# Values as stationary blocks in the last six attention layers

### What is the reference?

```python
def local_attention(q, k, v):            # one of six layers
    bq = q.reshape(b, h, nw, 32, d)
    bk2, bv2 = look(k), look(v)          # window before + own window: 64 keys
    sim = einsum('bhwie,bhwje->bhwij', bq, bk2) * 8.0
    sim = where(mask, -finfo.max, sim)
    attn = softmax(sim, -1)
    return einsum('bhwij,bhwje->bhwie', attn, bv2)

# full attention (rope), once, 16 heads of width 8
scores = einsum('bhqd,bhkd->bhqk', q, k) / sqrt(8)
ctx = einsum('bhqk,bhkd->bhqd', softmax(scores), v)
out = ctx @ W_out + b_out + X

# the layers
for i in range(6):
    x = attn_layer(shift_tokens(x), ...) + x
    x = ffn_layer(shift_tokens(x), ...) + x
```

### What does the change do?

Local attention, all six layers:

- VectorE divides the probabilities by their sums before the product, and turns them in 32x32 blocks from SBUF to SBUF. TensorE's transposes before and after the product and ScalarE's copy of the turned probabilities are gone.
- The product has the values stationary (32 rows by 64 columns) and 32 columns of probabilities moving, once for the keys of the window before and once for its own, added in PSUM. Its result is the output turned already.
- Values are projected once, all in the preparation; ScalarE copies whole tiles, and DMAs write a second copy shifted by 32 rows.

Rope attention, beside the last four:

- ScalarE divides the probabilities, VectorE turns them in 32x32 blocks. One product per 32-key block serves the four heads and all eight units, at the end of the block, and the output projection follows there at once; the separate output block after the last layer is gone. The split into bf16 halves is gone.
- The rope values are projected in blocks of 32 tokens, in two halves, both inside the feed-forward.

```diff
@@ class Local
+    def moves(self):
+        found = []
+        for i, (at, n) in enumerate(self.tiles):
+            more = self.projected[i][1] > n
+            found.append((i, slice(0, n if more else n - 32), i, slice(32, n + 32 if more else n)))
+            if not more:
+                found.append((i, slice(n - 32, n), i + 1, slice(0, 32)))
+        return found
+    def weigh(self, k, pe, i):
+        for pair in range(PAIRS):
+            for half in range(2):
+                v = (self.before, self.own)[half]
+                for j in range(self.tiles[i][1] // 32):
+                    for p in range(2):
+                        rows = slice(32 * j, 32 * j + 32)
+                        ins = pe.matmul(k.bank[64 * p:64 * p + 64, 4 + j, 32 * pair:32 * pair + 32], v[rows, i, p, DH * pair:DH * pair + DH],
+                                        self.pt[rows, i % 2, 4 * pair + 2 * p + half, :], start=half == 0, stop=half == 1)
+        return ins
+    def total(self, dve, own, i):
+        rows = self.tiles[i][1]
+        own.link(dve.tensor_reduce(self.sum[0:rows, i, :], self.flat(i), AX.X, ALU.add))
+        own.link(dve.reciprocal(self.sum[0:rows, i, :], self.sum[0:rows, i, :]))
+        return dve.tensor_tensor(self.flat(i), self.flat(i), self.sum[0:rows, i, :].unsqueeze(2).to_broadcast([rows, 2 * PAIRS, 64]), ALU.mult)
+    def turn(self, dve, i):
+        rows = self.tiles[i][1]
+        return dve.transpose(self.pt[0:rows, i % 2, :, :], self.p[0:rows, i, :, :, :].rearrange("p a b (c d) -> p (a b c) d", d=32))
+    def keep(self, k, act, i):
+        at, rows = self.tiles[i]
+        n = rows // 32
+        return act.copy(self.o[:, :, at:at + rows].rearrange("p a (j q) -> p j a q", q=32), k.bank[:, 4:4 + n, 0:32 * PAIRS].rearrange("p j (a q) -> p j a q", q=32))
@@ window_attention: vector
             first(0)
-            copy_values(ahead)
+            first(1)
             shift(0)
-            first(1)
-            copy_values(behind)
-            total(0)
-            shift(1)
             for i in range(TI):
                 if i + 2 < TI:
                     first(i + 2)
                 if i + 1 < TI:
-                    total(i + 1)
-                if i + 2 < TI:
-                    shift(i + 2)
-                divide(i)
+                    shift(i + 1)
+                total(i)
+                if i:
+                    turn(i - 1)
+            turn(TI - 1)
@@ class Rope
+    def project_values(self, pe, half):
         V = self.heads * self.dh
-        for i in range(T // P):
-            ins = pe.matmul(self.k.bank[:, 6, V * i:V * i + V], self.lx[:, P * i:P * i + P], self.wt[:, 4 * P:4 * P + V], start=True, stop=True)
+        if half:
+            pe.wait_ge(self.S["vc"], 1)
+        for i in range(16):
+            at = 512 * half + 32 * i
+            for r in range(4):
+                ins = pe.matmul(self.k.bank[32 * r:32 * r + 32, 6, V * i:V * i + V], self.lx[:, at:at + 32], self.wt[:, 4 * P:4 * P + V], start=True, stop=True)
+    def weigh(self, pe):
+        KB = T // 32
+        pe.wait_ge(self.S["turned"], len(self.units))
+        for n in range(0, KB, 4):
+            for c in range(4):
+                for r in range(4):
+                    rows, cols = slice(32 * r, 32 * r + 32), slice(32 * c, 32 * c + 32)
+                    ins = pe.matmul(self.k.bank[cols, 4 + r, 0:OWN], self.v[rows, n + c, :], self.pt[rows, n + c, :, :].rearrange("p a b -> p (a b)"),
+                                    start=n == 0, stop=n == KB - 4)
@@ window_and_rope: tensor
             for u in range(U):
-                rope.turn(pe, u, 0)
-                rope.turn(pe, u, 1)
+                if u in FIRST:
+                    scores(FIRST[u])
                 if u + 1 < U:
                     rope.scores(pe, u + 1)
-                i, at = step(u)
-                (turn, weigh, back)[at](i)
-                if at == 0 and i + 1 < TI:
-                    scores(i + 1)
-                rope.weigh(pe, u)
+                if u in WEIGH:
+                    weigh(WEIGH[u])
             pe.wait_ge(A["o"], TI - 1)
-            output(0, last)
-            back(TI - 1)
+            m.output(k, pe, wo, 1, 0, last).then_inc(A["out"], 1)
             pe.wait_ge(A["o"], TI)
-            output(last, m.width)
+            m.output(k, pe, wo, 1, last, m.width).then_inc(A["out"], 1)
+            rope.weigh(pe)
+            rope.product(pe, 0)
@@ window_and_rope: vector
             for u in range(U):
-                rope.low_half(dve, u, 0)
-                rope.low_half(dve, u, 1)
+                if u in FIRST:
+                    first(FIRST[u])
+                rope.invert(dve, u)
                 if u + 1 < U:
                     rope.greatest(dve, u + 1)
...
+                rope.turn(dve, u)
+                if u in SHIFT:
+                    shift(SHIFT[u])
+                if u in TOTAL:
+                    total(TOTAL[u])
+                if u in TURN:
+                    turn(TURN[u])
@@ window_and_rope: scalar
             for u in range(U):
-                rope.high_half(act, u, 0)
-                rope.high_half(act, u, 1)
...
+                rope.divide(act, u)
                 if u + 1 < U:
                     rope.exponent(act, u + 1)
...
+                if u in EXP:
+                    exp(EXP[u])
+                if u in KEEP:
+                    keep(KEEP[u])
+            rope.keep(act)
@@ window_layer: preparation
-            EARLY = 9
+            PRODUCTS = 2 * len(m.projected)
...
-                low, high = starts[e // 2]
...
+                at, size = m.projected[e // 2]
+                return pe.matmul(psum[0:size, :], sh[:, first + at:first + at + size], wv[:, e % 2, :], start=True, stop=True)
@@ gated_layer: tensor
                 if rope:
-                    rope.project_values(pe)
+                    rope.project_values(pe, 0)
...
+                if rope:
+                    rope.project_values(pe, 1)
                 for o in range(DI3):
                     rows = min(P, DI - P * o)
                     pe.wait_ge(R["h"], o + 1)
```

More of the change, by code:

```diff
@@ L499 @@
 class Local:
-    STEPS = ("scores", "read", "masked", "shifted", "exp", "turned", "pt", "pv", "ov", "back", "o", "dve", "values", "vcopied", "vcopied_too", "out", "stored")
+    STEPS = ("scores", "read", "masked", "shifted", "exp", "divided", "turned", "pv", "o", "dve", "values", "out", "stored")
     def __init__(self, k, ctx, name, win, rows, sems):
@@ L511, in __init__ @@
         width = self.width
+        TI = len(rows)
+        self.projected = [(at, n + 32 if i + 1 == TI and n < P else n) for i, (at, n) in enumerate(self.tiles)]
+        if rows[-1] == P:
+            self.projected.append((width, 32))
         self.q = k.sb(ctx, name + "_q", [P, PAIRS, width])
         self.k = k.sb(ctx, name + "_k", [P, PAIRS, self.halo + width])
-        self.v = k.sb(ctx, name + "_v", [P, self.nw + self.nw % 2, PAIRS * DH])
-        self.p = k.sb(ctx, name + "_p", [P, 2, PAIRS, 2, 64])
@@ new lines, in move_values, with scores @@
+    def move_values(self, sp):
+        for i, to, j, of in self.moves():
+            sp.dma_start(self.own[to, i, :, :].rearrange("p a b -> p (a b)"), self.before[of, j, :, :].rearrange("p a b -> p (a b)")).then_inc(self.S["values"], 16)
+    def scores(self, k, pe, i, first):
+        at, rows = self.tiles[i]
+        W = self.win
+        for pair in range(PAIRS):
+            for j in range(rows // W):
+                for p in range(2):
+                    r = slice(64 * p, 64 * p + 64)
+                    ins = pe.matmul(k.bank[W * j:W * j + W, first + p, 64 * pair:64 * pair + 64],
+                                    self.q[r, pair, at + W * j:at + W * j + W],
+                                    self.k[r, pair, at + W * j:at + W * j + 64], start=True, stop=True)
+        return ins
@@ new lines, in output, with flat, first @@
+    def output(self, k, pe, wo, bank, of, to):
+        for pair in range(PAIRS):
+            ins = pe.matmul(k.bank[:, bank, of:to], wo[:, pair, :], self.o[:, pair, of:to], start=pair == 0, stop=pair == PAIRS - 1)
+        return ins
+    def flat(self, i):
+        return self.p[0:self.tiles[i][1], i, :, :, :].rearrange("p a b c -> p (a b) c")
+    def first(self, k, dve, i, bank, scale):
+        rows = self.tiles[i][1]
+        wide = scale.rearrange("p (a b) -> p a b", b=2).unsqueeze(3).to_broadcast([rows, PAIRS, 2, 64])
+        return dve.tensor_tensor(self.p[0:rows, i, :, :, :], k.bank[0:rows, bank:bank + 2, :].rearrange("p b (a c) -> p a b c", c=64), wide, ALU.mult)
@@ L529, in window_attention, with _ @@
+def window_attention(k, m, wo, store, qscale, mask, load):
+    nc, S = k.nc, m.S
     TI = len(m.tiles)
     last = m.tiles[-1][0]
-    def uppers(n):
-        return sum(halves(e)[1] is not None for e in late[:n])
-    ahead, behind = range(min(4, len(late))), range(4, len(late))
     with nc.Block() as block:
+        @block.sync
+        def _(sp):
```

(106 more changed lines are left out.)

378 lines of the change are left out of this document (95 added, 283 removed).

### What does the profiler show before the change?

How to read it: one execution, slowest core, us unless ns; L and a number is a source line. 1 busy time by engine, 2 the same in 40 slices (tenths; PEclk the granted TensorE clock), 3 DMA queues, 4 the chain that set the end, 5 groups by cost and what they waited for, 6 DMA issues and landing times. The chain is left out here.

```text
span 1666.1 us, 42217 instructions; the slowest of 8 cores (1638.0 to 1666.1 us)
## 1 busy us (share of the span) xinstructions
PE 1370.9 (82%) x18146; PEld 809.5 (49%) x18146; DVE 1081.5 (65%) x1505; ACT 705.8 (42%) x1231; POOL 244.0 (15%) x216
## 2 busy tenths in 40 slices
PE   7999999757989989976587787778789788788785
PEld 3445489633555555554233632642563463365364
DVE  4824466448899889964657637647657666675664
ACT  4433355415555555534233333324445345344343
POOL 0001203300000100010004204203112201211310
PEclk9998999868999999996778988979899999799888
DMA  7001145213333332304013113103102202201300
GB/s 241 1 1 55 32 128 156 66 53 68 72 71 71 71 71 54 67 4 129 1 24 82 41 32 80 40 13 93 47 15 61 72 2 55 84 2 35 98 2 17
DMA packets 78987, 95.90 MB, mean 58 GB/s; under 512 B 11008, under 2 KB 65040, under 8 KB 77392
## 3 DMA queue, kind: packets, MB, share of 16 engines
q1 hardware_dynamic: 76432, 84.91, 19.4%
q0 software_dynamic: 2368, 8.29, 1.7%
HBM read 48.34 MB, written 5.24 MB: 32 GB/s over the span
## 5 line engine op out<-in xcount | busy, mean ns | idle before, releaser
L1707 DVE TENSOR_REDUCE l2a_top<-banks 128x1 f32<-128x1024 f32 x128 | 154.1, 1204 | 40.4 <-PE banks L1644 24.5
L1644 PE MATMUL banks<-l2a_k,l2a_q 64*128 64x512 f32 x512 | 144.6, 656 | 27.0 <-ACT g_branch L1746 11.7
L1676 PEld LDWEIGHTS banks<-l2a_pt,l2a_v 32*64 32x64 f32 x8192 | 121.8, 131 | 62.6 <-issue 61.0
L1676 PE MATMUL banks<-l2a_pt,l2a_v 32*64 32x128 f32 x8192 | 139.5, 276 | 12.4 <-issue 10.9
L1746 ACT ACTIVATE g_branch<-banks,l2a_top 128x1024 f32<-128x1024 f32 x64 | 71.4, 1115 | 86.6 <-DVE l2a_top L1707 86.6
L1746 ACT ACTIVATE s_branch<-banks,l2a_top 128x1024 f32<-128x1024 f32 x64 | 71.3, 1114 | 79.1 <-DVE l2a_top L1707 79.1
L2638 PE MATMUL banks<-l3f_sh,l3f_wq 128*128 128x448 f32 (+6 forms) x192 | 85.9, 530 | 13.3 <-PEq L2789 6.4
L2627 PE MATMUL banks<-l3f_sq,l3f_heads 128*16 128x448 f32 (+6 forms) x192 | 80.9, 507 | 10.9 <-ACT l3f_sq L2608 10.9
L2685 POOL TENSOR_TENSOR l3f_k<-l3f_k,l3f_part 128x480 f32<-128x480 f32 (+5 forms) x48 | 50.4, 1049 | 244.8 <-DVE l3f_part L2710 244.8
L1644 PEld LDWEIGHTS banks<-l2a_k,l2a_q 64*128 64x128 f32 x512 | 42.4, 191 | 84.8 <-ACT s_branch L1746 34.2
L1929 PE MATMUL banks<-l3a_k,l3a_q 128*128 128x512 f32 x128 | 70.7, 681 | 14.7 <-PEq L2588 14.7
(11 more groups left out here) (430 smaller groups left out, 2825.5 us busy)
## 6 DMA issues: line engine op xcount, KB each, us to landing
l2a_v<-l2a_ot SPq DMA_DIRECT2D x128, 128.0 KB, 3.2
l3f_wq<-in_l3f_wqk SPq DMA_DIRECT2D x7, 1024.0 KB, 5.1
moe_ew<-in_moe_experts SPq DMA_DIRECT2D x16, 386.0 KB, 5.1
l2a_q<-l2a_q SPq DMA_DIRECT2D x16, 256.0 KB, 3.7
l3f_wv<-in_l3f_wv SPq DMA_DIRECT2D x7, 512.0 KB, 5.7
l3f_wo<-in_l3f_wo SPq DMA_DIRECT2D x7, 512.0 KB, 3.7
l3f_rot<-l3f_straight SPq DMA_DIRECT2D x32, 112.0 KB, 2.3
l3f_rot<-l3f_straight SPq DMA_DIRECT2D x32, 104.0 KB, 2.2
```

The lines of the kernel that those rows point to most:

```text
L1644: ins = pe.matmul(k.bank[:, first + c, :], b.q[r, h ^ c, P * qi:P * qi + P], b.k[r, h, :], start=True, stop=True)
L1676: ins = pe.matmul(k.bank[DH * h:DH * h + DH, 4 + r, 0:P], b.v[rows, n, DH * h:DH * h + DH], pt[rows, m % 2, h, n, :, :].rearrange("p a b - ...
L1707: dve.tensor_reduce(top[:, u % 4:u % 4 + 1], both(banks(("unit", u))), AX.X, ALU.max, negate=True).then_inc(S["top"], 1)
```

### What were the times without the change?

| what | value |
|---|---|
| median time of 3 runs | 1667.29 us |
| time of the profiled execution | 1667.87 us |
| its span on the slowest core | 1666.1 us |
| TensorE matmul busy | 1370.9 us (82%) |
| VectorE busy | 1081.5 us (65%) |
| ScalarE busy | 705.8 us (42%) |
| GpSimd busy | 244.0 us (15%) |
| mean granted TensorE clock on the slowest core | 0.908 |

### What happened to the run time?

Run time went up by 2.6%.

| | before | after |
|---|---|---|
| timed executions, median | 1674.45 us of 4 (1667.04 to 1682.01) | 1724.59 us of 4 (1716.37 to 1781.77) |
| ratio | | 1.0255, 95% interval 1.0141 to 1.0370 |
| profiled execution, span of the slowest core | 1666.1 us | 1718.9 us |
| granted clock of that core, mean | 0.908 | 0.847 |

The ratios, and the medians from here on, leave out executions in which one die of the chip was disturbed; the changed kernel's median is then 1716.4 us. By these medians the change is a loss of some 42 us, and of 53 us between the two profiled executions.

The account below looks back on a forecast made before the run. No engine alone was taken to bound the last six layers, but chains of short steps between TensorE, VectorE and ScalarE. Terms -11, -9, -4, +20 and +8 summed to +4 us: 1671 us, 1643 to 1695 in 8 of 10 cases.

Parts of the forecast that it names:

- Preparations shorter by 11 us: Preparations of the last six layers, bound by TensorE: twelve fewer value products at about 1 us each, -11 us.
- The end without the separate rope output block: After the last layer: the separate rope output block goes, -4 us.
- The first two layers end 9 us earlier: First two layers: TensorE turns go, VectorE gains a 1.2 us turn a tile; each ends about 4.5 us earlier, -9.
- The rope block ends 5 us later each, 20 in all: Four rope layers: three local products chained with the rope units, then a serial output tail; +5 us each, +20.
- A record of the local product at 18.5 ns: Local product of a tile: 256 records at an earlier stage's 18.5 ns give 4.7 us, 1.5 more than before.
- Feed-forward 8 us longer: Rope values in small blocks add about 3 us to a feed-forward, the dropped bf16 split returns 1: +8 us.
- The other side, about 1692 us: Strongest way to a clearly slower end: 25 ns records, low-clock rope scores, rope blocks 10 to 12 us later; over 1% slower, 0.29.

### Why was the prediction wrong?

The forecast was 1671 us, 4 us above the kernel before; the change cost some 42 us. The main cause of the outcome: the changed kernel gives TensorE twice as many small local products (4416 records in place of 2208) and puts the rope product with its copy, projection and addition behind the store of each of the four rope blocks, where the next stage waits for them. With half of the local products left out the kernel took 1672.2 us instead of 1716.4, with the rope tail left out 1676.1, with both left out 1635.3; the kernel before took 1663.3 to 1674.5 in the sessions of these runs. In the kernel before, each local product issued twice alone costs 50 us (1713.2). TensorE's fall to 1.2 GHz inside and behind the products is a smaller part: in a kernel whose TensorE gaps were filled with unused work, giving the products 128 columns kept the clock up there (0.903 in the mean against 0.875) and took 18.5 us off. These parts overlap: ahead of the rope stores the loss of 18.1 us went with half of the products (272.6 us for the four blocks against 286.2 before the change), and it went with the clock kept up too (286.5).

- **Preparations shorter by 11 us:** right. They lost 9.0 us. The end without the separate rope output block: predicted 4 us without a row to show it, measured 2.4.
- **The first two layers end 9 us earlier, since only the turns to and from TensorE go: wrong, they end 11.3 us later.** The prediction saw that the end waits for TensorE's output. It priced a local product at 4.7 us, 1.5 more than before, but put none of that into these two layers, which have four products each. Those of 256 records took 5.6 to 6.0 us, and the whole output, 9.21 us in the first layer, followed the last product; before, 5.0 us of it ran ahead of the last tile's turn and copy, and only 2.0 us came last.
- **The rope block ends 5 us later each, 20 in all, with 4.7 us for a product and 1.9 for rope scores: the mechanism, a serial chain, was right, the size was not.** This is the step that failed most. It is about 53 us in all: 18.1 ahead of the stores and 34.8 behind them. In the third layer the chain from VectorE's first local turn (1215.84) to the add's end (1265.4) is 49.6 us, where 37 were counted. Of the 12.6 us, three products gave 2.2 (5.7, 5.5 and 5.1 against 4.7) and two sets of rope scores in the chain 3.3 (3.27 and 3.78 against 1.9). The largest part is the end of the chain. The steps that the prediction priced ahead of it (a turn 1.2, three products 14.1, two rounds of scores, maximum, exponential and copy 10.8) leave 10.9 us of the 37 for the output, the rope product at 4.7, its copy, projection and addition together. They took 17.8, 6.9 more: the output 8.0, as the whole of it stands on the path, at a granted clock of 0.67 in the mean, the rope product 6.0, the rest 3.8.
- **A record of the local product at 18.5 ns, the mean of a product of an earlier stage:** wrong both ways. In the third layer 178 to 187 records came 14 ns apart, and then TensorE paused for 1.1 to 1.6 us in the middle of a product, with nothing shown to wait for. With half of the products left out, those of 128 records had no such gap and took 2.04 us. The mean held neither number. The Trainium skill, page "TensorEngine Tiling (Array Packing)", section "Instruction Overhead", says that a matmul of very few columns takes no less time than one of about 60, and warns against tiling a dimension that is already small. The runs agree as far as they go: with 128 columns in place of 32 a product of the third layer took 5.5 us against 5.5 for the same one, so its columns did not set its length.
- **Feed-forward 8 us longer:** wrong in the good direction. Without the rope tail the feed-forwards of the rope layers are 1.9 us shorter than before, together; the 3 us that the prediction gave to the rope values in small blocks do not show there. The rope preparation ahead of the third layer rose by 2.9 us, for which the prediction had no term.
- **The other side, about 1692 us by records of 25 ns and rope scores at the low clock:** the low clock came (0.50 through a product and the scores behind it), the 25 ns did not (14 ns and a pause instead), and the time went beyond it. That sum too had no term for a loss in the first two layers, nor for an output of 8 us on the path.

What the pause inside a long product waits for, the profile does not name, but its DMA rows point to it. The stretch from 1230 to 1234 us of the changed kernel, which holds the pause from 1232.49 to 1233.91, in 40 slices of 0.1 us:

```profile
DMA  0000000000007000000000000000000000000000
q8 instruction: 1, 0.02, 1.9%
```

One packet of the queue that the profile calls "instruction" begins between 1231.2 and 1231.3; 1.9% of 16 engines' 4 us are 1.2 us, so it landed near 1232.45, some 1.4 us ahead of the pause's end. In 17 of the 20 local products of the last six layers such a pause of over 0.4 us comes after 102 to 199 records, 24 us together, and each of them ends 1.3 to 1.5 us after a packet of this queue has landed; the one pause in the local products of the kernel before (1.20 us) does so too. At the upper clock and with 128 columns the pauses stay (1.32 us in one), with half of the records they are gone. So TensorE most likely waits there for its own instructions, of which the changed kernel has more (168 packets on that queue in place of 143). No run changed the loading alone, so this is read from the times and not proved.

Still open is also what the tail and the products would cost in another place: no run moved the rope product to where other work runs beside it, or the local products out of the chain.

### What carries over to other kernels?

Count instructions as well as columns: two operands exchanged so that products have half the columns double the number of products, and 2208 more records put into the kernel before cost 50 us by themselves, about as much as the whole change lost. Less busy time of TensorE and VectorE (43.1 and 30.5 us) was no gain, since work moved into a serial tail; write out the chain from the last input to the store, with every step in it exposed, before pricing what is removed. And price a step by a stretch with the same shape, clock and length, not by the mean of another stage.

### What was unexpected of the hardware?

- Products of 32x64 tiles with 32 moving columns start 14 ns apart (183 in 2.79 us, clock 0.50); those of 64x32 tiles with 64 columns before started 24 ns apart (128 in 3.20 us, clock 1.00). The Trainium skill, page "TensorE: Matmul & The Clock Gate", section "Wait — 56ns, not 53.3ns?", states that successive starts never come closer than about 25 ns, however few the columns. The old tiles come near it, the new ones do not keep to it; here the measurement decides.
- Within a product of 192 or 256 such records TensorE pauses, for 1.1 to 1.6 us in the third layer, with nothing shown to wait for, and each pause ends 1.3 to 1.5 us after a packet of the instruction queue has landed. A product of 256 records takes over 2.5 times as long as one of 128 (5.1 to 6.0 us against 2.04).
- The clock can fall within one product: with the gaps filled it was 1.00 at the start of the first layer's first product, of 32 columns, after 2.39 us in which TensorE stood idle, and 0.50 before its end; the block's mean was 0.67. With 128 columns in the same products the block's mean was 0.90.
